# A recommender tower with pairwise bilinear terms: groups turned by VectorE, ids as 16-bit halves, the first layer in parts, twelve fields picked and twenty-eight gathered

### What does this kernel compute?

```python
e = jnp.stack([tbl_0[ids[:, 0]], ..., tbl_39[ids[:, 39]]], axis=1)   # (512, 40, 32)
iidx, jidx = jnp.triu_indices(40, k=1)
xi, xj = e[:, iidx, :], e[:, jidx, :]
z = jnp.einsum('bpd,pde,bpe->bp', xi, bilinear_matrices, xj)          # (512, 780)
h = jnp.concatenate([z, dense_ctx], axis=1)                           # (512, 796)
h = jnp.maximum(h @ W_top1 + b_top1, 0.0)                             # 512 wide
h = jnp.maximum(h @ W_top2 + b_top2, 0.0)                             # 256 wide
y = h @ W_top3                                                        # (512, 1)
```

### What was edited?

A fourth group is no longer picked: three groups (twelve fields) are picked in 26 rounds, seven are gathered. The gathered tables lie in one array, so that one indirect DMA takes 32 samples of all four fields of a group (16 a group, 112 in all, 96 before); GpSimd first adds each table's first row to the ids. The rows then lie so that VectorE's transpose of 32x32 blocks turns a whole group into `xt`; TensorE's transposes through `t_ps` and ScalarE's copies of them go. The ids of the picked groups come as 16-bit integers and are compared as they are, without ScalarE's conversion. The first layer's early blocks go in two parts (blocks 0 to 2 and 3 to 4) of single matmuls spread over the units; VectorE adds the second part to the first ("join"), and one block less is left for the time behind the units. The sums follow the products at a distance of two units with four product buffers, one and three before, and TensorE waits for a `y_ps` bank half a unit at a time.

```diff
 FIELD = [
-    [1, 3, 5, 9], [17, 19, 21, 23], [0, 2, 4, 7], [6, 8, 10, 13], [12, 15, 16, 20],
-    [18, 25, 27, 28], [22, 26, 32, 33], [11, 14, 30, 31], [35, 36, 24, 29], [38, 34, 37, 39],
+    [1, 3, 5, 9], [17, 19, 21, 23], [0, 2, 4, 7], [24, 29, 38, 39], [6, 8, 10, 13], [12, 15, 16, 20],
+    [18, 25, 27, 28], [22, 26, 32, 33], [11, 14, 30, 31], [35, 36, 34, 37],
...
-HOT_POS = [0, 1, 3, 5]
-HOT_ROWS = [8, 8, 10, 10]
+
+HOT_POS = [0, 1, 3]
+HOT_ROWS = [8, 8, 10]
...
+CHUNKS = BATCH // DIM
...
-PROD_UNITS = 3
-LAG = 1
+PROD_UNITS = 4
+LAG = 2
 HOT_RING = 4
-ID_RING = 2
 PIECE_RING = 2
-
-WIDE_ROUNDS = 2
...
-EARLY_BLOCKS = 4
+
+PARTS = [(0, 3), (3, 5)]
+LATE_BLOCK = 5
+L1_STEP = [(i, m, b) for i in range(len(PARTS)) for m in range(M1) for b in range(*PARTS[i])]
...
-    "turn": [1, 6, 14, 20, 30, 40],
-    "hot": [-1] * 8 + [-1, -1, -1, 0, 0, 0, 0, 0] + [2, 2, 2, 3, 3, 3, 4, 4, 5, 5]
-    + [7, 7, 8, 8, 9, 9, 10, 11, 12, 13],
-    "l1": [34, 36, 38, 42],
+    "hot": [-1, -1, -1, -1, -1, -1, -1, -1, -1, -1, -1, 0, 0, 1, 1, 1, 1, 2, 2, 3, 3, 3, 4, 4, 4, 4],
+    "l1": [19, 23, 27, 28, 28, 28, 29, 32, 33, 34, 35, 35, 42, 43, 46, 47, 51, 52, 53, 53],
+    "turn": [1, 9, 15, 21, 28, 35, 43],
...
 def vector_schedule():
 
-    steps = [("hot", j) for j, after in enumerate(AFTER["hot"]) if after <= 0]
-    steps.insert(len([j for j, after in enumerate(AFTER["hot"]) if after < 0]) + 1, ("unit", 0))
-    for k in range(1, UNITS):
+
+    early = [j for j, after in enumerate(AFTER["hot"]) if after < 0]
+    steps = [("hot", j) for j in early]
+    for k in range(UNITS):
+        steps += [("turn", g) for g, before in enumerate(AFTER["turn"]) if before == k]
+        if k == 0:
+            first = [("hot", j) for j, after in enumerate(AFTER["hot"]) if after == 0]
+            steps += first[:1] + [("unit", 0)] + first[1:]
+            continue
         steps += [("hot", j) for j, after in enumerate(AFTER["hot"]) if after == k]
         steps.append(("unit", k))
+        steps += [("join", L1_STEP[n][1]) for n, after in enumerate(AFTER["l1"]) if after == k
+                  and L1_STEP[n][0] == 1 and L1_STEP[n][2] == PARTS[1][1] - 1]
...
+    def bank_free(engine, what, k):
+
+        before = fills[:fills.index((what, k))]
+        if before and read_by_vector(*before[-1]):
+            engine.wait_ge(joined, len([s for s in before if read_by_vector(*s)]))
+        elif before:
+            engine.wait_ge(t_out, len([s for s in before if not read_by_vector(*s)]))
+
+    def x_there(engine, t):
 
         if t in HOT_POS:
-            o = HOT_POS.index(t)
-            return fills_to("hot", ROUND.index((o, HOT_ROWS[o] - 1)))
-        return fills_to("turn", GATHER_POS.index(t))
+            fill = fills.index(("hot", picked(HOT_POS.index(t))))
+            engine.wait_ge(t_out, len([s for s in fills[:fill + 1] if not read_by_vector(*s)]))
+        else:
+            engine.wait_ge(turned, GATHER_POS.index(t) + 1)
...
-        ids_sb = sb("ids_sb", [P, BT, FIELDS], I32)
-        x_rows = sb("x_rows", [P, len(GATHER_POS), BT, G, DIM])
+        ids_sb = sb("ids_sb", [P, GATHERS * CHUNKS], I32)
+        first_row = sb("first_row", [P, GATHERS * CHUNKS], I32)
+        row = sb("row", [P, GATHERS * CHUNKS], I32)
...
-        hot_id = sb("hot_id", [P, ID_RING, G * BATCH], I32)
+        hot_id = sb("hot_id", [P, HOTS, G * BATCH], I16)
         number = sb("number", [P, HOTS, MAX_ROWS])
-        hot_id16 = sb("hot_id16", [P, ID_RING, G * BATCH], F16)
...
-            pool.wait_ge(ids_in, 16)
-            for g, t in enumerate(GATHER_POS):
-                for f in range(G):
-                    field = FIELD[t][f]
-                    for bt in range(BT):
-                        row = bass.IndirectOffsetOnAxis(ap=ids_sb[:, bt, field:field + 1], axis=0)
-                        pool.indirect_dma_start(out=x_rows[:, g, bt, f, :], out_offset=None,
-                                                in_=tables[field], in_offset=row).then_inc(gathered[g], 16)
+            pool.wait_ge(ids_in, 32)
+            nc.gpsimd.tensor_tensor(row[:], ids_sb[:], first_row[:], ALU.add).then_inc(row_done, 1)
+            pool.wait_ge(row_done, 1)
+            for g in range(GATHERS):
+                for c in range(CHUNKS):
+                    n = g * CHUNKS + c
+                    pool.indirect_dma_start(out=x_rows[:, g, c, :], out_offset=None, in_=rows,
+                                            in_offset=bass.IndirectOffsetOnAxis(ap=row[:, n:n + 1], axis=0)
+                                            ).then_inc(gathered[g], 16)
...
-            def narrow_ids(o):
-                act.wait_ge(hot_id_in[o], 16)
-                if o >= ID_RING:
-
-                    act.wait_ge(hot_done, sum(HOT_ROWS[:o - ID_RING + 1]))
-                nc.scalar.activation(hot_id16[:, o % ID_RING, :], hot_id[:, o % ID_RING, :],
-                                     ACT.Copy).then_inc(hot_id16_done, 1)
-
-            for o in range(ID_RING):
-                narrow_ids(o)
             for what, k in steps:
-                if fills_bank(what, k):
-                    if what == "hot":
-                        act.wait_ge(hot_used, k + 1)
-                    else:
-
-                        act.wait_ge(t_done, len([s for s in fills[:fills_to(what, k)] if s[0] != "hot"]))
-                    if what == "l1":
-                        if k == 0:
-                            act.wait_ge(head_in, 16 * 4)
-                        nc.scalar.activation(h1[:, k, :], t_ps[:], ACT.Identity, bias=b1_sb[:, k:k + 1]).then_inc(t_out, 1)
-                    else:
-                        t = GATHER_POS[k] if what == "turn" else HOT_POS[ROUND[k][0]]
-                        nc.scalar.activation(xt[:, t, :], t_ps[:], ACT.Copy).then_inc(t_out, 1)
-                    if what == "hot" and ROUND[k][0] + ID_RING < HOTS:
-                        narrow_ids(ROUND[k][0] + ID_RING)
+                if what == "hot" and ends_bank(what, k):
+                    act.wait_ge(hot_used, k + 1)
+                    nc.scalar.activation(xt[:, HOT_POS[ROUND[k][0]], :], t_ps[:], ACT.Copy).then_inc(t_out, 1)
+                if what == "l1" and ends_bank(what, k) and L1_STEP[k][0] == 0:
+                    m = L1_STEP[k][1]
+                    if m == 0:
+                        act.wait_ge(head_in, 16 * 4)
+                    act.wait_ge(part_done, m + 1)
+                    nc.scalar.activation(h1[:, m, :], t_ps[:], ACT.Identity, bias=b1_sb[:, m:m + 1]).then_inc(t_out, 1)
...
-                    if k < WIDE_ROUNDS:
-                        ids_of = hot_id
-                    else:
-                        ids_of = hot_id16
-                        dve.wait_ge(hot_id16_done, o + 1)
                     nc.vector.tensor_scalar(hot[:, k % HOT_RING, :, :].rearrange("p f b -> p (f b)"),
-                                            ids_of[:, o % ID_RING, :], number[:, o, r:r + 1], None,
+                                            hot_id[:, o, :], number[:, o, r:r + 1], None,
                                             ALU.is_equal).then_inc(hot_done, 1)
...
+                if what == "turn":
+                    t = GATHER_POS[k]
+                    dve.wait_ge(gathered[k], 16 * CHUNKS)
+                    nc.vector.transpose(xt[:, t, :], x_rows[:, k, :, :].rearrange("p c d -> p (c d)")).then_inc(turned, 1)
+                if what == "join":
+                    dve.wait_ge(part_done, M1 + k + 1)
+                    nc.vector.tensor_tensor(h1[:, k, :], t_ps[:], h1[:, k, :], ALU.add).then_inc(joined, 1)
...
-                    for b in range(EARLY_BLOCKS, BLOCKS - 1):
+                    for b in range(LATE_BLOCK, BLOCKS - 1):
...
-                if what == "turn":
-                    if k == 0:
-                        pe.wait_ge(eye_in, 16)
-                    pe.wait_ge(gathered[k], 16 * BT * G)
-                    wait_bank("turn", k)
-                    for bt in range(BT):
-                        rows = x_rows[:, k, bt, :, :].rearrange("p f d -> p (f d)")
-                        last = nc.tensor.transpose(t_ps[:, bt * P:(bt + 1) * P], rows, eye[:])
-                    last.then_inc(t_done, 1)
                 if what == "l1":
-                    m = k
-                    if m == 0:
+                    i, m, b = L1_STEP[k]
+                    first, end = PARTS[i]
+                    if i == 0 and m == 0 and b == first:
                         pe.wait_ge(w1_in, 16)
-                        pe.wait_ge(z_out, EARLY_BLOCKS)
-                    wait_bank("l1", m)
-                    for b in range(EARLY_BLOCKS):
-                        last = nc.tensor.matmul(t_ps[:], w1_sb[:, b, m * P:(m + 1) * P], z_t[:, b, :],
-                                                start=(b == 0), stop=(b == EARLY_BLOCKS - 1))
-                    last.then_inc(t_done, 1)
+                    if b == first:
+                        bank_free(pe, "l1", k + end - first - 1)
```

(117 more changed lines are left out.)

1 line of the change is left out of this document (removed).

### Where does the old version spend its time?

The page is one execution under the profiler, slowest core; times in us unless marked ns, Lnnn a source line. Parts: engine busy times, 40 slices in busy tenths (PEclk is TensorE's granted clock), DMA queues, the critical chain, the costliest instruction groups (busy, mean ns, idle before and its releaser), DMA issues.

```text
span 216.5 us, 3263 instructions
## 1 busy us (share of the span) xinstructions
PE 182.4 (84%) x1392; PEld 55.0 (25%) x1392; DVE 162.2 (75%) x158; ACT 25.7 (12%) x33; POOL 98.1 (45%) x100
## 2 busy tenths in 40 slices
PE   0097694998599998899988899999998899999993
PEld 0032121332133221221212222322222121233433
DVE  0699869998999989989989993473957898960500
ACT  2331223002010021010100101011201010001411
POOL 4787777777877777777777770000000000000000
PEclk9999999999999999999999999999999999999998
DMA  6998079920000100100010000000000000000000
GB/s 227 372 401 283 12 292 421 402 58 12 12 15 11 16 12 12 17 13 12 14 16 12 14 13 3 5 0 0 3 0 0 0 3 0 0 3 0 0 0 0
DMA packets 7950, 14.55 MB, mean 67 GB/s; under 512 B 2784, under 2 KB 6000, under 8 KB 7296
## 3 DMA queue, kind: packets, MB, share of 16 engines
q1 hardware_dynamic: 4432, 12.65, 15.2%
q0 software_dynamic: 3072, 1.58, 4.3%
q10 hardware_dynamic: 432, 0.12, 0.2%
HBM read 14.33 MB, written 0.00 MB: 66 GB/s over the span
## 4 chain that ended last, share of the span: by engine, by line
PE 54%; DVE 32%; issue 7%; DMA 3%; ACT 1%; SPq 0%; DVEq 0%
DVE prod L345 26%; PE y_ps L423 23%; PE z_ps L446 7%; PE t_ps L385 7%; PE t_ps L405 7%; PE y_ps L369 3%; DVE hot L320 3%; PE y_ps L460 3%; DMA table<-hot_tables 3%; DVE rest L330 2%; PE y_ps L454 2%; DVE low L332 1%; PE t_ps L396 1%; PE t_ps L469 1%; ACT xt L289 1%
## 5 line engine op out<-in xcount | busy, mean ns | idle before, releaser
L345 DVE TENSOR_TENSOR prod<-y_ps,xt 128x1024 f32<-128x1024 f32 x110 | 124.1, 1170 | 26.6 <-PE y_ps L423 19.3
L217 POOL DMA_INDIRECT x_rows<-tbl,ids_sb x96 | 97.9, 1019 | 31.6 <-issue 29.0
L423 PE MATMUL y_ps<-xt,m_sb 32*128 32x512 f32 x420 | 62.6, 639 | 11.0 <-DVE prod L345 10.8
L446 PE MATMUL z_ps<-prod,sel 128*32 128x512 f32 x420 | 58.5, 604 | 0.2
L385 PE MATMUL t_ps<-hot,table 128*32 128x512 bf16 x144 | 15.9, 403 | 19.2 <-DVE low L332 17.3
L320 DVE TENSOR_SCALAR hot<-hot_id,number 128x2048 bf16<-128x2048 f16 (+1 forms) x36 | 26.8, 788 | 6.2 <-DMA hot_id<-hot_ids 6.2
L423 PEld LDWEIGHTS y_ps<-xt,m_sb 32*128 32x128 f32 x420 | 17.5, 183 | 49.8 <-DVE prod L345 32.1
L446 PEld LDWEIGHTS z_ps<-prod,sel 128*32 128x32 f32 x420 | 8.7, 107 | 43.6 <-DVE prod L345 34.0
L385 PE MATMUL t_ps<-hot,low 128*32 128x512 bf16 x144 | 15.6, 393 | 0.0
L385 PE MATMUL t_ps<-hot,rest 128*32 128x512 bf16 x144 | 15.6, 393 | 0.0
L405 PE MATMUL t_ps<-z_t,w_sb 128*128 128x512 f32 x32 | 14.8, 605 | 0.0
(11 more groups left out here) (20 smaller groups left out, 37.2 us busy)
## 6 DMA issues: line engine op xcount, KB each, us to landing
hot_id<-hot_ids SPq DMA_DIRECT2D x4, 1024.0 KB, 4.9
w_sb<-w SPq DMA_DIRECT2D x1, 1792.0 KB, 13.9
x_rows<-tbl,ids_sb POOLq DMA_INDIRECT x96, 2.4
table<-hot_tables SPq DMA_DIRECT2D x2, 640.0 KB, 10.5
table<-hot_tables SPq DMA_DIRECT2D x2, 512.0 KB, 6.8
m_sb<-mats SPq DMA_DIRECT2D x1, 640.0 KB, 9.0
m_sb<-mats SPq DMA_DIRECT2D x1, 576.0 KB, 7.7
m_sb<-mats SPq DMA_DIRECT2D x1, 512.0 KB, 6.8
```

The source lines that it names most:

```text
L217: pool.indirect_dma_start(out=x_rows[:, g, bt, f, :], out_offset=None, in_=tables[field], in_offset=row).then_inc(gathered[g], 16)
L345: nc.vector.tensor_tensor(prod[:, k % PROD_UNITS, 2 * half:2 * half + w, :], y_ps[:, 2 * slot:2 * slot + w, :], xt[:, t, :].unsqueeze(1).t ...
L423: last = nc.tensor.matmul(y_ps[:, 2 * slot + s % 2, :], m_sb[rows, k, :], xt[rows, u, :], start=True, stop=True)
L446: last = nc.tensor.matmul(z_ps[s * DIM:(s + 1) * DIM, :], window, prod[:, k % PROD_UNITS, s, :], start=starts, stop=(k >= last_unit(b) - 1 ...
```

### How fast was the old version?

| what | us |
|---|---|
| time, median of 3 runs (lowest to highest) | 220.88 (219.36 to 221.36) |
| the profiled execution: its time, its span | 218.29, 216.5 |
| TensorE (PE) busy | 182.4 |
| VectorE (DVE) busy | 162.2 |
| ScalarE (ACT) busy, GpSimd (POOL) busy | 25.7, 98.1 |
| picking matmuls, 432 in 36 rounds, busy | 47.1 |
| product matmuls `y_ps` and summing matmuls `z_ps`, busy | 62.6, 58.5 |
| splitting a picked table of 128x1280 on VectorE, each of two steps | 1.49 |
| ScalarE's conversion of a group's ids to f16, each of four | 1.91 |
| first layer, the step `t_ps<-z_t,w_sb`: 32 matmul records, busy | 14.8 |

### Did it help?

The kernel now needs 4.6% less time.

The changed kernel takes 210.17 us, median of 4 runs (209.25 to 210.52), against 220.12 us of the kernel before in the same comparison: 10 us less, a ratio of 0.954 with a 95% interval of 0.947 to 0.960.

A forecast was written before the change was run, and what follows sets the result against it. The prediction took the last gathers, landing near 155 us ahead of unit 43, to bound the stream; units to about 190 us plus the shortened tail gave a 213 us span. It took 209 us, plus 3 us: 212 us, between 204 and 217.

The forecast's parts named there:

- What bounds the units: Units before: VectorE and TensorE take turns, 2.45 us a unit; behind the last turn, 2.2 us of TensorE each.
- What the removed group is worth: Ten picked rounds gone: 13 us of TensorE, some 10.5 us of VectorE; stream alone reaches unit 43 near 148 us.
- Where the gathers bind: Ahead of unit 43: 112 gathers, starting near 5 us, 1.32 us apart; the last lands near 155 us, the stream waits.
- From the last turn to the end: Behind the wait at unit 43: twelve units of 2.2 us and seven first-layer matmuls of 0.9 us, to about 190 us.
- The tail: From the last product to the end of the span: 26.3 us before, falling by 3.6 us.
- The small terms: On VectorE: seven turns estimated at 0.7 us each and four joins of 0.7 us.
- The danger named: VectorE's comparison on 16-bit integers takes 1.28 us, 14 us over 26 rounds; with doubled turns, time about 227 us; slower 0.05.
- the sum itself: Whole kernel: stream waits to near 155 us, reaches about 190 us, then the shortened tail: span about 213 us.
- a wait that might be partly hidden: Wait for the last gathers ahead of unit 43: if partly hidden, or gathers come closer, span 205 to 209 us.

### Why was the prediction right, and where its steps missed?

The main cause first. What makes the 10 us is how the units are fed and how the first layer is cut up: sums two units behind the products with half-unit waits, and a first layer in single matmuls with one block less behind the units. With the coupling of before alone put back, the time was 214.6 us; with the first layer alone put back, 217.8 us; with both, 219.7 us, a ratio of 0.9997 to the kernel before, although the fourth picked group stayed away. That group had to go too, but its removal does not pay by itself: with it picked again and all else changed, the ratio was 0.9945.

The traces show where the removed work went. The changed kernel has one group more to gather, and its chain of waits lies on the queue of gathers until the group of unit 21 has landed at 92.8 us. There it is 2.0 us ahead of the kernel before (unit 21 ends at 96.0 us, 98.0 before). Of the 8.1 us by which the span of the profiled execution fell, 3.1 come in the stream behind that and 3.0 in the tail. Coupling, first layer and removed group, undone one by one, lose 4.4, 7.6 and 8.1 us between medians (5.0, 7.6 and 9 us by the ratios), 20 us in sum, for a gain of 10 us, so they do not add up: a part of each is there only with the others. With the first layer put back the chain lay on the gathers up to 111 us, so a part of the room was spent waiting for them; in the other two runs it left the gathers earlier, and why those two overlap stays open. VectorE's turns and the 16-bit ids were in every run; what they bring by themselves stays open.

Point by point:

- **What bounds the units: right.** The prediction had those of the kernel before tied by VectorE and TensorE handing over, 2.45 us a unit, and took 2.2 us of TensorE for each behind the last turn. With the looser coupling they follow 2.26 us apart and TensorE is busy throughout from about 95 us on; with the coupling of before put back they follow 2.45 us apart again, and the time was 4.4 us longer.
- **What the removed group is worth: too high.** The prediction took 13 us of TensorE and had the stream reach unit 43 near 148 us without gathers in the way. The group put back cost 8 to 9 us, and the stream reached unit 43 at 153.5 us in the changed kernel (160.2 before), 6.7 us earlier and not 13. The queue of gathers had left 2.0 us of lead at unit 21.
- **Where the gathers bind: the step that failed.** The prediction looked at the last group only: it was to land near 155 us, and the stream to wait some 7 us for it. It was turned at 154.2 us, after a wait of only 0.7 us, during which TensorE had work. The gathers bound at the other end of the kernel. Their start moved from 3.1 to 7.7 us, against the predicted 5 us, because the table of first rows took 5.5 us to land beside large loads (2.0 us when it was loaded first), and VectorE waited 7.1 us for the first group, whose turn stood ahead of unit 1. What set the time was the fourth gathered group, which unit 21 needs. The prediction's own rate puts it at 92 us (5 us, 64 gathers of 1.32 us, 2.4 us to land), while a stream 13 us ahead of the kernel before would have been there at 82 us (unit 20 ended at 94.7 us before). It landed at 92.8 us. With the first turn moved to its place of use, ahead of unit 3, there was no gain but a time of 212.4 us: the wait came back at unit 21 as one of 4.9 us. With the first rows loaded ahead of the row numbers the gathers started at 4.1 us and the time was 208.6 us.
- **From the last turn to the end: right.** Twelve units and seven first-layer pieces were taken as 33 us from 156 to 190 us; from the last turn's end at 154.9 us to the last product's at 188.2 us it took 33.3 us.
- **The tail: the saving right, the base 3 us too long.** Predicted 3.6 us less; the two late steps fell from 3.63 to 1.91 us each, 3.4 us, and from the last product to the end it took 20.2 us instead of 23.2 us. The prediction's 26.3 us counted from a product that ended near 190 us and was not the last one; that one ended at 193.3 us.
- **The small terms: right.** A turn was estimated at 0.7 us and took 0.708 us, a join at 0.7 us and took 0.681 us. The danger named, a comparison that loses its rate on 16-bit integers, did not come: 0.754 us.

So the number, 212 us against 210.17 us measured, rests on sound durations and some luck. The 155 us at unit 43 came out (the last turn ended at 154.9 us), but not for the reason given: the stream came there 5.5 us later than predicted, just as the last gathers landed, and waited 0.7 us instead of 7. And the sum itself gave a span of 213 us. The prediction took 209 us instead, for a wait that might be partly hidden, without a term of its own for it. The span was 208.4 us; what the sum had too much was mostly the 3.1 us in the base of the tail.

### What carries over to other kernels?

An engine that outruns a slow queue gains nothing, and may lose: here a lead of 4.1 us turned into one idle stretch of 4.3 us, and TensorE came out of it at half clock. Work out from the queue's rate when each group lands, not only the last, and set it beside the place where it is first needed. Spread independent matmuls over the places where the stream waits, and put each in-order wait no earlier than its data is needed, but look at the next wait behind it before you count the gain. When several parts of a change each seem to be worth nearly the whole gain, undo them one by one and together: here each was needed, and neither the removed group alone nor the other two without it brought more than about 1 us.

### What did the runs show of the hardware?

TensorE's clock fell with its idle time within one kernel. TensorE's timeline at the first matmuls behind the turn ahead of unit 21, in the changed kernel:

```profile
94.89 1.13 PE L418 MATMUL y_ps<-xt,m_sb 32*128 32x512 f32 x4 [0.37 <-DVE prod L354]
```

The same place in a run of the changed kernel in which the first gathered group is turned ahead of unit 3 and not of unit 1:

```profile
94.72 2.08 PE L418 MATMUL y_ps<-xt,m_sb 32*128 32x512 f32 x4 [4.32 <-DVE prod L354]
```

Behind 0.37 us of idle time the four matmuls took 1.13 us, behind 4.32 us they took 2.08 us, and the granted clock was 0.50 for all of the stretch from 96 to 102 us. The Trainium skill, "TensorE: Matmul & The Clock Gate", Part 1, says that the throttled state is the default and activity lifts it; the traces agree, with 0.50 behind the gaps of 6.5 us (changed kernel, ahead of unit 1) and 4.3 us, and 1.00 once matmuls had run again. The first matmuls of the changed kernel ran slow as well:

```profile
10.87 0.62 PE L388 MATMUL t_ps<-hot,table 128*32 128x512 bf16 x4 [10.87 <-DVE low L334]
...
16.06 0.39 PE L388 MATMUL t_ps<-hot,table 128*32 128x512 bf16 x4
```

Four of them took 0.62 us, as behind the gap of 6.5 us, and 0.39 us from about 15 us on. The column of the granted clock says 1.00 for both, so at the start of a kernel the durations are the better sign of the clock. The kernel before does the same (0.62 us at 10.99 us).

A gather held GpSimd for 0.944 us in the median, but for up to 1.76 us at the front. GpSimd's timeline of the changed kernel in the stretch where VectorE runs comparisons (to 35.7 us) and the table's splits (35.7 to 38.7 us):

```profile
34.94 1.02 POOL L243 DMA_INDIRECT x_rows<-rows,row  x1 [0.30 <-issue]
36.27 1.76 POOL L243 DMA_INDIRECT x_rows<-rows,row  x1 [0.30 <-issue]
38.34 1.22 POOL L243 DMA_INDIRECT x_rows<-rows,row  x1 [0.30 <-issue]
```

The Trainium skill, "GPSIMD Engine Reference", section 1, "Specifications", says that GpSimd's SBUF interfaces are shared with VectorE, with contention from instructions in a 2-port mode or with two SBUF inputs. The rows agree with it, as the splits have two SBUF inputs. Two runs that moved or added such splits bear it out. In the run that turns the first gathered group ahead of unit 3 the same two splits ran from 29.3 to 32.3 us, and the long gather came with them:

```profile
29.85 1.76 POOL L243 DMA_INDIRECT x_rows<-rows,row  x1 [0.30 <-issue]
```

With sixteen fields picked, the fourth group's splits ran from 59.7 to 62.7 us, and there a second such gather started, at 60.2 us, of 1.77 us. In the changed kernel the 91 gathers that met neither a comparison nor a split took 0.94 to 0.95 us.
